# Linear attention and LSTM in one kernel: the context is accumulated transposed, and the early input projection is split around the last turns

**Profiler page.** One profiled execution on the slowest core, in us unless ns is written; L12 is line 12 of the kernel. 1 busy time (PEld: TensorE's weight loads), 2 busy tenths in 40 slices (PEclk: granted clock), 3 DMA queues, 4 the chain that ended last, 5 costly groups with the idle time before them and its releaser, 6 DMA issues.

```text
span 646.8 us, 23925 instructions; the slowest of 8 cores (637.9 to 646.8 us)
## 1 busy us (share of the span) xinstructions
PE 596.8 (92%) x9836; PEld 547.3 (85%) x9836; DVE 478.7 (74%) x1653; ACT 382.1 (59%) x1266; POOL 266.4 (41%) x447
## 2 busy tenths in 40 slices
PE   2998999999978976999999999999999999999784
PEld 1686888888867766999999999999999999999633
DVE  5486888788864997777777777777777777777794
ACT  4484888787634896554555455545545545544484
POOL 3458677787783441222222222222222222222285
PEclk9997999999998997999999999999999999999997
DMA  6521011110000000000000000000000000000005
GB/s 160 192 42 32 19 34 34 34 33 3 2 1 0 2 1 1 4 3 4 3 5 3 2 4 4 4 3 4 2 4 3 5 3 3 4 3 4 3 1 149
DMA packets 12400, 13.13 MB, mean 20 GB/s; under 512 B 1656, under 2 KB 11262, under 8 KB 12032
## 3 DMA queue, kind: packets, MB, share of 16 engines
q1 hardware_dynamic: 12288, 11.56, 6.4%
HBM read 9.20 MB, written 2.36 MB: 18 GB/s over the span
## 4 chain that ended last, share of the span: by engine, by line
PE 55%; DVE 2%; issue 1%; POOL 1%; ACT 1%; DVEq 0%; ACTq 0%; POOLq 0%
PE g L1361 28%; PE g L62 26%; PE g L1395 1%; DVE w L1512 1%; DVE inc L1521 0%; DVE inc L1517 0%; POOL sums L1254 0%; POOL sums L1260 0%; DVE cpair L1456 0%; ACT incs L1308 0%; DVE cpair L1451 0%; ACT gi L1273 0%; ACT sums L1313 0%; DVE hop L1461 0%; DVE joint L1506 0%
## 5 line engine op out<-in xcount | busy, mean ns | idle before, releaser
L1361 PE MATMUL g<-hop,whh 128*128 128x64 f16 x6000 | 204.8, 193 | 2.3 <-DVE hop L1461 2.2
L1361 PEld LDWEIGHTS g<-hop,whh 128*128 128x128 f16 x6000 | 196.3, 98 | 5.7 <-DVE hop L1461 2.8
L62 PE MATMUL g<-xr_words,wih 128*128 128x192 f16 (+2 forms) x2064 | 191.7, 246 | 0.3 <-PEq L106 0.3
L62 PEld LDWEIGHTS g<-xr_words,wih 128*128 128x128 f16 x2064 | 166.4, 98 | 0.5 <-issue 0.5
L1273 ACT ACTIVATE gi<-g 128x128 f32<-128x128 f32 x252 | 56.4, 275 | 144.8 <-PE g L1361 140.9
L1187 POOL TENSOR_TENSOR hid<-fo,tc 128x64 f32<-128x64 f32 x144 | 49.4, 364 | 155.5 <-ACT tc L1281 155.5
L1451 DVE SCALAR_TENSOR_TENSOR cpair<-gi 128x64 f32<-128x64 f32 x252 | 49.9, 227 | 80.5 <-ACT gi L1273 80.5
L1456 DVE TENSOR_TENSOR_SCAN cpair<-fo,cpair 128x128 f32<-128x128 f32 x252 | 93.3, 412 | 0.0
L1187 POOL TENSOR_TENSOR warm_h<-fo,tc 128x64 f32<-128x64 f32 x108 | 36.6, 358 | 123.6 <-ACT tc L1281 123.6
L1281 ACT ACTIVATE tc<-cpair 128x64 f32<-128x64 f32 x252 | 65.7, 261 | 30.9 <-DVE cpair L1456 24.0
L697 PE MATMUL g<-wsp,spl_parts 128*128 128x256 f16 x576 | 74.0, 286 | 1.7 <-DVE wsp L879 0.9
(11 more groups left out here) (169 smaller groups left out, 762.1 us busy)
## 6 DMA issues: line engine op xcount, KB each, us to landing
xc<-x SPq DMA_DIRECT2D x16, 256.0 KB, 2.8
out<-inc SPq DMA_DIRECT2D x9, 256.0 KB, 2.7
xr_words<-w_ih SPq DMA_DIRECT2D x1, 1024.0 KB
xr_words<-w_hh SPq DMA_DIRECT2D x1, 1024.0 KB, 8.1
wun_both<-w_spline SPq DMA_DIRECT2D x3, 256.0 KB, 5.7
rows<-txt SPq DMA_DIRECT2D x2, 256.0 KB, 7.3
ekT_both<-w_ih SPq DMA_DIRECT2D x1, 512.0 KB
squares<-w_qkv SPq DMA_DIRECT2D x1, 384.0 KB, 7.7
```

What stands on the lines that cost most here:

```text
L62: return pe.matmul(out[:, g, :, cols], wih[:, wp, kc, m, :], xr[:, xp, kc, l0:l0 + GROUP, k0 + cols.start:k0 + cols.stop], start=(opens an ...
L1361: last = pe.matmul(gates(s, half, m // 2)[:, m % 2, k, :], whh[:, part[0], kc, half * 4 + m, :], hop[:, par, part[1], kc, :], start=False, ...
```

**Old kernel.**

- median of 3 runs: 647.02 us (645.64 to 683.48)
- the profiled execution: 648.76 us, span of its slowest core 646.8 us
- spans of the 8 cores: 637.9 to 646.8 us, mean granted TensorE clock 0.975 to 0.983
- busy share of the span: PE 92%, DVE 74%, ACT 59%, POOL 41%
- granted clock by slices of 16.2 us: 0.9 or more but for slices 3 (0.7), 12 (0.8, from 194 us) and 15 (0.7, from 243 us)
- output rows of one block, L832 x8 passes: 3.78 us at 193.93, 2.49 at 197.51, 1.99 at 220.53
- 8 turns of a block, L851: 1.04 us at 232.82
- DVE at the end of the context: csum 0.35 and 0.29 us, cnorm 0.35, cw 0.42, cwg 0.42
- turn and copy of the last queries: PE L705 0.44 us, ACT L591 0.38 us
- chain that ended last: PE g L1361 28%, PE g L62 26% of the span

**Computes.**

```python
# tokens: 4096 of an image (silu and sigmoid splines, projected to 256) and 512 of text, T = 4608
h = concat([tok(x), txt], axis=1)
xn = rmsnorm(layernorm(h)) ; q, k, v = split(xn @ w_qkv)         # 4 heads of 32
q = softmax(q, over the 32 features) * SCALE
k = softmax(concat([mem_k, k]), over all tokens)
context = einsum('bhdn,bhen->bhde', k, v)                         # 32x32 for each head
out = einsum('bhde,bhdn->bhen', context, q)
h = h + rmsnorm(out @ w_out + b_out) + layernorm(h)
x = layernorm(h)
# LSTM over T tokens, hidden 256: gates = x @ W_ih.T + h @ W_hh.T + biases
# then y = 2 h + prefix sums * fw + suffix sums * bw, and the residual
```

**Modification.** The context products swap their operands, so the accumulators hold the context transposed. The early part is masked and projected by `w_out` ahead of the last context block; the late part is projected by itself; `zinv` and `fade` now scale rows of the projected parts, and transposition and copy are gone. The share, the turn and the copy of the last queries come after the first output products. The early projection is issued in two parts: segments 0 to 36 (tokens of blocks 0 to 4) ahead of the turns of block 7, and segments 37 to 50 after all turns. Block 7's f16 parts are made half by half, as the last block's were.

```diff
-    return slice(0, (blocks * tokens - (L - WARM) - GROUP) // L + 2)
+    return (blocks * tokens - (L - WARM) - GROUP) // L + 2
...
-            if j == N - 1:
-
-                ragged = (0, k0 - 1, 1, first - (k0 - 1) * LSEG, k0 * LSEG - first)
-                return [found[0], (slice(0, 1), *ragged), found[1], (slice(1, 2), *ragged)]
+            if j >= N - 2:
+
+                ragged = [(0, k0 - 1, 1, first - (k0 - 1) * LSEG, k0 * LSEG - first)]
+                if k1 * LSEG < last:
+                    ragged.append((k1 * LSEG - first, k1, 1, 0, last - k1 * LSEG))
+                return [p for h in range(HALVES) for p in (found[h], *[(slice(h, h + 1), *r) for r in ragged])]
...
+        def highs(j, half):
+
+            return j + 1 + max(0, j - (N - 2)) + (half if j >= N - 2 else 0)
...
             queries_exp(C - 1)
-            queries_kept(C - 1)
-            act.wait_ge(cT_psum, 1)
-            act.activation(cT[:], p_c[:, 0:P], ACT.Copy).then_inc(cT_ready, 1)
...
                     ins.then_inc(sq_ready, 1)
+                    if k == 0:
+                        queries_kept(C - 1)
...
-                        if n == len(pieces(j - 1)) - 1 or j == N and n == 1:
+                        if n == len(pieces(j - 1)) - 1 or j >= N - 1 and n == len(pieces(j - 1)) // 2 - 1:
                             ins.then_inc(xhi_ready, 1)
...
-                    mm = pe.matmul((p_k if late else p_c)[:, 0:P], ekT[n % 2][:, t, :], v_all[:, BLOCKS[n] * WIDE + t, :],
+                    mm = pe.matmul((p_k if late else p_c)[:, 0:P], v_all[:, BLOCKS[n] * WIDE + t, :], ekT[n % 2][:, t, :],
...
             context(7)
+            pe.wait_ge(cT_early, 1)
+            pe.matmul(p_c[:, P:P + E], cT_parts[:, 0, :], wo[:], start=True, stop=True).then_inc(early_cw_psum, 1)
             pe.wait_ge(mem_trs, 1)
-            pe.matmul(p_k[:, 0:P], mem_eT[:], mv[:], start=False, stop=False)
+            pe.matmul(p_k[:, 0:P], mv[:], mem_eT[:], start=False, stop=False)
             context(8).then_inc(c_psum, 1)
 
-            turned_queries(C - 1)
-
-
-            pe.wait_ge(cn_ready, 1)
-            pe.transpose(p_c[:, 0:P], cnorm[:], ident[:]).then_inc(cT_psum, 1)
-            pe.wait_ge(cT_ready, 1)
-            pe.matmul(p_c[:, P:P + E], cT[:], wo[:], start=True, stop=True).then_inc(cw_psum, 1)
+            pe.wait_ge(cT_late, 1)
+            pe.matmul(p_mem[:, P:P + E], cT_parts[:, 1, :], wo[:], start=True, stop=True).then_inc(cw_psum, 1)
             pe.wait_ge(cw_ready, 1)
-            pe.wait_ge(qT_ready, C)
+            pe.wait_ge(qT_ready, C - 1)
...
             out_rows(0, cw, p_y, sq_ready, y_psum)
+            turned_queries(C - 1)
             pe.wait_ge(cwg_ready, 1)
             out_rows(0, cwg, p_yg, h1_ready, yg_psum)
...
                 if j + AHEAD < N:
+                    if j + AHEAD == 1:
+                        pe.wait_ge(qT_ready, C)
                     out_rows(j + AHEAD, cw, p_y, sq_ready, y_psum)
+                if j == N - 1:
+
+                    pe.wait_ge(sq_ready, N)
+                    pe.wait_ge(parts, SPLIT)
+                    pe.wait_ge(xlo_ready, N - 4)
+                    early = slice(0, early_segments(T, N - 4, WC))
+                    for n, work in enumerate(X_WORK):
+                        if n == len(X_WORK) // 2:
+                            pe.wait_ge(h1_ready, N)
+                        x_matmul(pe, [bank[0:2], bank[2:4]], wih, xr, 0, work, early, True)
...
-            pe.wait_ge(sq_ready, N)
-            pe.wait_ge(h1_ready, N)
-            pe.wait_ge(parts, SPLIT)
-            pe.wait_ge(xlo_ready, N - 2)
-            early = early_segments(T, N - 2, WC)
+            middle = slice(early_segments(T, N - 4, WC), early_segments(T, N - 2, WC))
             for work in X_WORK:
-                x_matmul(pe, [bank[0:2], bank[2:4]], wih, xr, 0, work, early, True)
+                x_matmul(pe, [bank[0:2], bank[2:4]], wih, xr, 0, work, middle, False)
...
             keys_copied(8)
-            queries_share(C - 1)
+            dve.wait_ge(early_psum, 1)
+            dve.tensor_tensor(cT_parts[:, 0, :], p_c[:, 0:P], head_mask[:], ALU.mult).then_inc(cT_early, 1)
...
-            dve.wait_ge(early_psum, 1)
-            dve.tensor_scalar(csum[:], p_c[:, 0:P], fade[:, 0:1], None, ALU.mult).then_inc(csum_ready, 1)
+            dve.tensor_tensor(fade_zinv[:], zinv[:], fade[:], ALU.mult).then_inc(zstep, 1)
+            dve.wait_ge(zstep, 5)
+            dve.wait_ge(early_cw_psum, 1)
+            dve.scalar_tensor_tensor(cw_early[:], p_c[:, P:P + E], fade_zinv[:, 0:1], bo[:], ALU.mult, ALU.add)\
+                .then_inc(zstep, 1)
             dve.wait_ge(c_psum, 1)
-            dve.wait_ge(csum_ready, 1)
-            dve.tensor_tensor(csum[:], csum[:], p_k[:, 0:P], ALU.add).then_inc(csum_ready, 1)
-            dve.wait_ge(csum_ready, 2)
-            dve.scalar_tensor_tensor(cnorm[:], csum[:], zinv[:, 0:1], head_mask[:], ALU.mult, ALU.mult)\
-                .then_inc(cn_ready, 1)
+            dve.tensor_tensor(cT_parts[:, 1, :], p_k[:, 0:P], head_mask[:], ALU.mult).then_inc(cT_late, 1)
+            dve.wait_ge(zstep, 6)
             dve.wait_ge(cw_psum, 1)
-            dve.tensor_tensor(cw[:], p_c[:, P:P + E], bo[:], ALU.add).then_inc(cw_ready, 1)
+            dve.scalar_tensor_tensor(cw[:], p_mem[:, P:P + E], zinv[:, 0:1], cw_early[:], ALU.mult, ALU.add)\
+                .then_inc(cw_ready, 1)
             dve.wait_ge(cw_ready, 1)
             dve.tensor_tensor(cwg[:], cw[:], go[:], ALU.mult).then_inc(cwg_ready, 1)
+            queries_share(C - 1)
...
                     if n in some:
-                        dve.wait_ge(xhi_ready, j + 1 + int(j == N - 1 and n >= 2))
+                        dve.wait_ge(xhi_ready, highs(j, 2 * n // len(pieces(j))))
...
                 if j >= N - 1:
-                    xlo(j - 3, (0, 1, 2, 3))
+                    xlo(j - 3, range(6))
```

More of the change, by code:

```diff
@@ L147, in token_phase @@
         fade = sb("fade", [P, 1])
-        csum = sb("csum", [P, P])
+        cT_parts = sb("cT_parts", [P, 2, P])
+        fade_zinv = sb("fade_zinv", [P, 1])
+        cw_early = sb("cw_early", [P, E])
         zinv = sb("zinv", [P, 1])
-        cnorm = sb("cnorm", [P, P])
-        cT = sb("cT", [P, P])
         cw = sb("cw", [P, E])
@@ L269, in token_phase @@
         fade_ready = sem("fade_ready")
-        csum_ready = sem("csum_ready")
         early_psum = sem("early_psum")
@@ L273, in token_phase @@
         zstep = sem("zstep")
-        cn_ready = sem("cn_ready")
-        cT_psum = sem("cT_psum")
-        cT_ready = sem("cT_ready")
+        cT_early = sem("cT_early")
+        cT_late = sem("cT_late")
+        early_cw_psum = sem("early_cw_psum")
         cw_psum = sem("cw_psum")
@@ L1336, in _ @@
             PER_PAIR = len(X_WORK) // 4
-            late = slice(early_segments(T, N - 2, OUT).stop, S)
+            late = slice(early_segments(T, N - 2, OUT), S)
             for n, work in enumerate(X_WORK):
```

**Predicted.** Chains of handoffs, with no engine full, were taken to bound two stretches, ahead of the first output rows and the first LSTM step. Gains of 2.0 and 1.5 us gave 647.0 - 3.5 = 643.5; stated 643.3 us, range 640.8 to 646.2.

**Outcome.** The kernel needs nearly the same time, 0.47% less.

The changed kernel took 642.85 us in the median of 9 runs (642.26 to 647.2). The kernel before had 643.49 to 714.33 us in the 9 runs beside it; its median, 649.97, holds runs with one die at a lower clock, so the comparison is of undisturbed runs alone: the ratio is 0.9953, 95% interval 0.993 to 0.9976. That is 3.0 us less, a real gain and inside 2%.

A forecast was written before the change was run, and what follows sets the result against it.

The forecast's parts named there:

- the first stretch: From the last context product to the first output rows: a chain of handoffs sets the time, net gain 2.0 us.
- the transposed chain: Ahead of the first output rows: mask, product with w_out and one combination; rows start near 192.0, gain 1.9 us.
- the lower clock: First output products, 3.78 us at the lower clock: with less idling ahead this may not happen, entered at 0.4 us.
- the moved queries: The last queries' turn now stands between output products, where it costs about 0.3 us.
- strongest way to the other side: Moved projection at lower clock delays last turns, small VectorE operations wait behind GpSimd: both gains vanish, some 648 us.
- The second stretch: Last turns to first LSTM step: most early projection moves into TensorE's wait, VectorE ends last, LSTM starts 1.5 us sooner.
- Nothing touches the 126 recurrent steps, so their time is carried over: The recurrent LSTM steps: untouched by the change, so their time was taken as unchanged.

**Why the total was near and three of its terms were not.**

The main cause of the measured 3.0 us (ratio 0.9953, interval 0.993 to 0.9976) is that the last queries' share no longer stands on VectorE ahead of the context's scales and sums. With that move alone the kernel took 643.08 us, ratio 0.9956. The second cause is the early projection moved into TensorE's wait: alone it gave 645.63 us, ratio 0.9977 with an interval that just touches 1, and 1.8 us in the trace. Together they put the recurrence's start 5.75 us earlier, and more than 2 us of it were given back afterwards.

The step of the forecast that failed is its price for the first stretch. It put the transposed chain at a gain of 1.9 us, the lower clock at 0.4, and the moved queries at a loss of 0.3, net 2.0. Measured were 2.45 us to the first rows, all of which the queries' move alone gives, and 1.5 us more behind them, where the clock no longer fell. Its second failed step is that everything behind the first LSTM step was carried over unchanged: the recurrence lost 1.2 us and the closing stretch 1.5, as medians of the cores.

- **The bound of the first stretch: right in place, wrong in reason.** The forecast said that a chain of handoffs between the last context product and the first rows sets the time, and that replacing normalisation, turn and copy by a mask and a combination gains 1.9 us. (Its own terms, from 189.6, add up to 191.0 to 191.7 and not to the 192.0 that it used, so they gave 2.2 to 2.9.) The stretch did shrink, from 9.3 to 6.85 us counted from the memory entries' turn. But the turn and the copy were not what it cost: with both kept and only the queries moved it was 6.8. In the kernel before, the share of the last queries took 2.37 us on VectorE, against 0.42 when nothing is in its way, while GpSimd's subtraction ran from 187.29 to 189.41, and the four small operations for the scales, which end 0.66 us after they start at 189.61, queued behind it. The sum of the context's parts started 1.92 us after the context was complete; with the queries moved alone it started 0.04 us after. The forecast saw the held VectorE only as the 0.84 us until the share ended, and entered the move of the queries as a cost of 0.3; that cost was right, 16.8 us from the rows to the first turns against 16.5 with the queries in front and TensorE kept busy. The transposed form added nothing to the stretch once the queries were moved: it made the context complete 0.44 us later, where the forecast had 0.5 to 1.2, and the rest of the chain 0.43 us shorter. Its mask was itself held 0.5 us (an estimate from the rows) by a one-column VectorE operation that took 1.87 us beside GpSimd's subtraction, the very wait that the forecast had named as its strongest way to the other side. The Trainium skill, page "SBUF — State Buffer", section "Who interferes with whom", states that a VectorE instruction with two SBUF inputs contends with a GpSimd instruction that reads SBUF, and that the port pair they share is an exclusive lock. The trace agrees: the share (two SBUF inputs) starts 0.03 us after GpSimd's subtraction and ends 0.28 us after it.
- **The clock: right in kind, far too small.** The forecast entered 0.4 us for the first output products no longer running at the lower clock. Before, the granted clock was 0.66 of full speed between 190 and 200 us on the profile's core, a stretch spent partly at 1.2 and partly at 2.4 GHz. The first rows took 3.45 to 3.78 us before and 1.99 after, on all 8 cores, and the way from the rows to the first turns took 18.0 to 18.9 us before and 16.8 after, in the median 1.5 us less. The product with w_out ahead of the rows took 1.22 us on five of the eight cores before and 0.70 on all of them after; these 0.5 us are part of the 2.45. That idling was the reason is shown by filling it: with 17 useless turns in the chain of the kernel before, all 8 cores ran the rows in 1.99 us and the product with w_out in 0.70. This is also what is left for the transposed context to do: with the queries alone moved four cores of eight still fell to the lower clock, with both none did. The size was at hand before the change: the same group of products took 3.78 us at the lower clock and 1.99 us later in the same trace, a difference of 1.8, and 0.4 was entered.
- **The second stretch: right.** The forecast had the remainder of the projection short and VectorE's f16 parts as the new end, 1.5 us sooner (its terms give 1.2: from 255.65 to 255.13 less 1.0 plus 0.3). VectorE ended last and the projection change alone gave 1.8 us.
- **"Nothing touches the 126 recurrent steps, so their time is carried over": wrong.** Their code is the same, but they took 354.4 us and more instead of 353.5. VectorE runs three instructions more ahead of them, and it pauses at fixed places of its sequence. With three more in front, the pauses fall just ahead of the low parts of h, for which TensorE waits. Three memsets of one column put ahead of the old kernel made its recurrence 354.4 us, with the same five long steps; one memset ahead of the changed kernel brought it back to 353.3 to 353.6 on the cores without a slow start. So 1.0 us of the gain was lost to instruction placement. What VectorE does in the pause wasn't shown.
- **The start of the recurrence: not foreseen.** With the projection short, TensorE stands idle for up to 2.2 us before the phases change, and before it was 0.3. On three of eight cores the first 64 products then took 3.8 to 4.0 us instead of 2.76, and the recurrence on those cores was about 0.8 us longer than on the others. These three had idled 2.1 to 2.2 us; a fourth that had idled 2.1 kept 2.76, and so did the four with 0.7 to 1.1. No run put work into this gap.
- **The closing stretch: open.** From the last gate activation to the end it was 36.75 us before and 38.3 in the changed kernel, in the median of 8 cores, though no instruction of it was changed. On the slowest core the first 8 product passes of this stretch took 5.37 us instead of 3.67, which is the lower clock again:

```profile
601.20 1.75 PE L1374 MATMUL g<-hop,whh 128*128 128x64 f16 x48 [1.08 <-DVE hop L1474]
604.63 5.37 PE L1402 MATMUL g<-hid,wdiff 128*128 128x512 f32 x8 [1.68 <-POOL hid L1200]
```

  The changed kernel shows the 5.37 us on four of its eight cores, the one with only the projection changed on two, the one with the queries put back on two, and the changed kernel with one memset more on none. In the four profiles of kernels with the old projection (before, the queries alone moved, the turns, the three memsets) it is on none of 32 cores. TensorE's idle time just ahead is the same in all of them, 1.68 us. So the drop was seen only with the split projection, on 8 of 32 cores, in one profile of each kernel; no run shows a cause. It is also not the whole lengthening, since a core without it took 38.3 us. The other kernels that were run had medians from 36.65 to 37.75, and cores from 36.1 to 38.5.

The forecast gain of 3.5 us (643.5 us by its own sum, 643.3 as stated) came near the measured 3.0 and 642.85 by luck, because these errors cancel: the gain ahead of the recurrence was 5.75 instead of 3.5, and the loss behind it was not in the sum at all. The change did stay within 2%, as was thought likely.

**What to carry to other kernels.**

When a chain is slow, look at what else the engines on it do in between: work of no urgency that stands in program order ahead of the chain's small operations costs its own time, its waits for another engine and everything queued behind it. Here moving it was worth 2.45 us, and removing steps of the chain added nothing to that. Count a shortened idle stretch of TensorE twice, once as time and once at the clock that follows, and look where the time saved turns into a new idle stretch. In a long unrolled loop whose steps wait for one engine, compare the long steps of two versions by number: if the same code has them at other places, the count of instructions ahead of the loop is the first thing to test, and one small instruction can move them.

**What the runs showed of the hardware.**

- VectorE's pauses come at fixed places of its instruction sequence, on all 8 cores alike. Count VectorE's instructions in the trace, its semaphore waits included and the first as number 0. In the changed kernel the idle times of 0.25 to 0.38 us that nothing explains stand ahead of numbers 699, 827, 1211, 1339 and 1851, all of them a multiple of 128 apart. The same five numbers come in the old kernel with three memsets in front. In the kernel before they are 956 and 1468, and with one memset ahead of the changed kernel 700 and 1852, one place on, with 0.16 to 0.17 us idle; there the pause shows ahead of the semaphore wait before them (955, 1467, 699 and 1851), again a multiple of 128 from the others. Depending on which instruction the pause meets, it costs the step 0.14 to 0.35 us or nothing. The Trainium skill, page "Runtime: NRT & Kernel Launch", section "Instruction fetch mechanics", has each engine's instructions refilled in blocks of 256 and the cost mostly hidden. If the pauses are that, which no run shows, they came at half the distance here by the trace's count, and 1.4 us of 354 were not hidden in the changed kernel; the measurement decides.
- A one-column product of VectorE (0.16 us in the run with the queries put back) took 1.87 us beside GpSimd's subtraction of 128x1024. Small operations pay the whole wait. The one-column reciprocal just ahead of it, which reads one input, took 0.16 us beside the same subtraction.
- The slowest core is often decided by the start-up: the memory entries' turn came between 176.1 and 184.7 us on the cores of the kernel before, and the slowest core of its profile was the one at 184.7. Stretches counted from such a mark differ by a few tenths between cores, and show in one look what the whole time, with its interval of 0.5%, does not.
